# Attention scores of a decoder layer from two float32r parts instead of three bfloat16 parts, two heads on the two halves of TensorE's rows

## The diff under test

q and k are cut into two parts of 12 bits instead of three bfloat16 parts, kept as float32. The parts are made with a multiplication by 4097 and two subtractions: two VectorE operations and one GpSimd operation per piece, where two ScalarE casts and two VectorE subtractions stood. Three part products (high·high, high·low, low·high) take 48 rows. Heads 0 and 1 of a group lie on rows 0 to 47, heads 2 and 3 on rows 64 to 111, and the score and unit matmuls read their operands as float32r. Successive units alternate between the two halves; the two matmuls of one exponential pair lie on different halves as well. All units of a layer have the same width (512 columns in "s", 402 in "c", the last ones overlapping). The minus maximum takes two rows instead of three and four row transfers instead of three. GpSimd sets the whole K tile to one at the start of the layer, where three rows of it were set at the start of the slots. Single tensors take the place of one arena.

```diff
-ROWS = 6 * DH
-MROWS = 3
-Q_PARTS = (0, 0, 0, 1, 1, 2)
-K_PARTS = (0, 1, 2, 0, 1, 0)
+HALF = 64
+NPAIR = HG // 2
+ROWS = 3 * DH
+MROWS = 2
+CUT = 4097.0
+Q_PARTS = (0, 0, 1)
+K_PARTS = (0, 1, 0)
+LOADS = 2 * len(K_PARTS)
...
-        KA, a = carve(0, [HG, N], BF16)
-        KB, a = carve(a, [HG, N], BF16)
-        Q, a = carve(a, [NCH, HG, CH], BF16)
+        KA = stage.enter_context(nc.sbuf_tensor("KA", [P, NPAIR, N], F32))
+        KB = stage.enter_context(nc.sbuf_tensor("KB", [P, NPAIR, N], F32))
+        Q = stage.enter_context(nc.sbuf_tensor("Q", [P, NCH, NPAIR, CH], F32))
...
@@ split, GpSimd
+                    pool.memset(KA[:, :, :], 1.0).then_inc(ka1_s, 1)
+                    def low_part(j):
+                        pool.wait_ge(p2_s, j + 1)
+                        pool.tensor_tensor(PRT[:, j % 4, 1, 0:size], F[:, j % 2, 0:size],
+                                           PRT[:, j % 4, 0, 0:size], ALU.subtract).then_inc(p3_s, 1)
@@ split, VectorE
-                            dve.tensor_tensor(R[:, j % 2, 0:size], F[:, j % 2, 0:size],
-                                              PRT[:, j % 4, 0, 0:size], ALU.subtract).then_inc(r1_s, 1)
+                            dve.scalar_tensor_tensor(R[:, j % 2, 0:size], F[:, j % 2, 0:size], CUT,
+                                                     F[:, j % 2, 0:size], ALU.mult, ALU.subtract).then_inc(r1_s, 1)
-                        dve.tensor_tensor(PRT[:, j % 4, 2, 0:size], R[:, j % 2, 0:size],
-                                          PRT[:, j % 4, 1, 0:size], ALU.subtract).then_inc(p3_s, 1)
+                        dve.scalar_tensor_tensor(PRT[:, j % 4, 0, 0:size], F[:, j % 2, 0:size], CUT,
+                                                 R[:, j % 2, 0:size], ALU.mult, ALU.subtract).then_inc(p2_s, 1)
@@ split, ScalarE
-                        act.activation(PRT[:, j % 4, 1, 0:size], R[:, j % 2, 0:size], ACT.Copy).then_inc(p2_s, 1)
-                        act.activation(PRT[:, j % 4, 0, 0:size], F[:, j % 2, 0:size], ACT.Copy).then_inc(p1_s, 1)
@@ slots
-            quarter = [keys * i // 4 for i in range(5)]
+            quarter = keys // 4 + keys % 4 % 2 + (keys // 4 + keys % 4 % 2) % 2
+            quarters = [min(quarter * i, keys - quarter) for i in range(4)]
+            def unit_of(n):
+                n %= UNITS
+                return n % 2, n // 32, n // 8 % 4, n // 2 % 4
...
@@ slots, TensorE, a unit
-                            head, tile, k = n % UNITS // 16, n % 16 // 4, n % 4
+                            half, pair, tile, k = unit_of(n)
...
-                            lo, hi = quarter[k], quarter[k + 1]
-                            pe.matmul(bank[:, 0:hi - lo], Q[0:ROWS, q % NCH, head, tile * P:(tile + 1) * P],
-                                      source[0:ROWS, head, lo:hi], start=True, stop=True).then_inc(mx_s, 1)
+                            lo, at = quarters[k], half * HALF
+                            pe.matmul(bank[:, 0:quarter],
+                                      Q[at:at + ROWS, q % NCH, pair, tile * P:(tile + 1) * P].bitcast(F32R),
+                                      source[at:at + ROWS, pair, lo:lo + quarter].bitcast(F32R),
+                                      start=True, stop=True).then_inc(mx_s, 1)
@@ slots, TensorE, scores
-                        for h in (2 * pair, 2 * pair + 1):
-                            mm = pe.matmul(PS[0:rows, h, :], KA[0:ROWS + MROWS, h, kt * P:kt * P + rows],
-                                           Q[0:ROWS + MROWS, c, h, :], start=True, stop=True)
+                        for half in range(2):
+                            r = slice(half * HALF, half * HALF + ROWS + MROWS)
+                            mm = pe.matmul(PS[0:rows, 2 * pair + half, :],
+                                           KA[r, pair, kt * P:kt * P + rows].bitcast(F32R),
+                                           Q[r, c, pair, :].bitcast(F32R), start=True, stop=True)
```

More of the change, by code:

```diff
@@ L16 @@
 F32 = mybir.dt.float32
-BF16 = mybir.dt.bfloat16
+F32R = mybir.dt.float32r
 ALU = mybir.AluOpType
@@ L48 @@
 R1V, R2V, R2O, R3V, R3O, RG1, RBE1, RG2, RBE2 = range(9)
+CROSS_STATS = (0, 1, 3, 5)
 def build(nc, x, ctxT, wpack, wkv, we, wg, bcols, brows, bg, bexp, out):
@@ L76, in build, with carve @@
         rstd = sb("rstd", [P, NT])
-        ones = sb("ones", [P, NT])
+        cuts = sb("cuts", [P, NT])
         CTXO = sb("CTXO", [P, NT, D])
         ctxT_sb = CTXO[:, :, :].rearrange("p t d -> p (t d)")[:, 0:2 * CTX].rearrange("p (c t) -> p c t", c=2)
[L81 to L86, removed]
+        rs = sb("rs", [P, 2])
+        nmax = sb("nmax", [P, 2])
+        nbias = sb("nbias", [P, 2])
+        rr = sb("rr", [P, 2])
+        stage = ExitStack()
+        def carve(at, shape):
+            words = 1
             for d in shape:
-                n *= d
-            words = n * (2 if dt == BF16 else 4) // 4
-            assert at + words <= ARENA, (at, words)
+                words *= d
+            assert at + words <= arena.shape[1], (at, words)
             v = arena[:, at:at + words]
-            if dt == BF16:
-                v = v.bitcast(BF16)
             names = "abcd"[:len(shape)]
@@ L186, in _ @@
                 pool.memset(ident[:, :], 0.0).then_inc(const_rdy, 1)
-                pool.memset(identb[:, :], 0.0).then_inc(const_rdy, 1)
                 pool.memset(mhalf[:, :], -0.5).then_inc(const_rdy, 1)
[L189 to L193, removed]
+                pool.memset(cuts[:, :], CUT).then_inc(const_rdy, 1)
+                pool.wait_ge(const_rdy, 3)
+                pool.affine_select(out=ident[:, :], in_=ident[:, :], compare_op=ALU.not_equal, fill=1.0,
+                                   base=0, pattern=[[-1, P]], channel_multiplier=1).then_inc(const_rdy, 1)
                 for g in range(NCH):
@@ L345, in _ @@
             def _(pe):
-                pe.wait_ge(const_rdy, 6)
+                pe.wait_ge(const_rdy, 4)
                 def unit(u):
@@ L431, in _ @@
                 tile(NT - 1, 1, False, False, True)
-        KA, a = carve(0, [HG, N], BF16)
-        KB, a = carve(a, [HG, N], BF16)
-        Q, a = carve(a, [NCH, HG, CH], BF16)
-        V, a = carve(a, [NT, D])
-        VG, a = carve(a, [NT, HG, 2 * DH])
+        stage.close()
+        KA = stage.enter_context(nc.sbuf_tensor("KA", [P, NPAIR, N], F32))
+        KB = stage.enter_context(nc.sbuf_tensor("KB", [P, NPAIR, N], F32))
+        Q = stage.enter_context(nc.sbuf_tensor("Q", [P, NCH, NPAIR, CH], F32))
+        arena = stage.enter_context(nc.sbuf_tensor("arena_h", [P, 14200], F32))
+        V, a = carve(0, [NT, D])
+        VG, a = carve(a, [NT, HG, 2 * DH])
+        mxs, a = carve(a, [2, 16, 4])
+        nm, a = carve(a, [16])
+        nt, a = carve(a, [16])
+        nu, a = carve(a, [16])
+        mparts, a = carve(a, [8, 16])
+        rc, a = carve(a, [4, HG])
+        mrow, a = carve(a, [P])
+        warm, a = carve(a, [2])
         p_at = a
@@ L517, in heads_layer @@
             split = [u for u in units if u[0] in "KQ"]
-            pe_s, act_s, dve_s, stat_s, mv_s, var_s, rstd_s, h_s, p1_s, r1_s, p2_s, p3_s, one_s = (
-                sname(n) for n in ("pe", "act", "dve", "stat", "mv", "var", "rstd", "h", "p1", "r1",
-                                   "p2", "p3", "one"))
+            pe_s, act_s, dve_s, stat_s, mv_s, var_s, rstd_s, h_s, r1_s, p2_s, p3_s, one_s, ka1_s = (
+                sname(n) for n in ("pe", "act", "dve", "stat", "mv", "var", "rstd", "h", "r1",
+                                   "p2", "p3", "one", "ka_one"))
             st_s = [sname(f"st{i}") for i in range(4)]
@@ L531, in stored, with heads_of, load_k, load_q @@
                     sp.wait_ge(st_s[i % 4], 16 * (i // 4 + 1))
-            def load_k(sp, g, to, lo, hi, loaded, blocks=range(6)):
+            def heads_of(scr, part, g, half):
+                first = (g * HG + half * NPAIR) * DH
+                return scr[part, first:first + NPAIR * DH, :].rearrange("(h d) t -> d h t", h=NPAIR)
+            def load_k(sp, g, to, lo, hi, loaded, blocks=range(LOADS)):
                 for b in blocks:
[L536 to L541, removed]
-                for b in blocks:
[L543 to L546, removed]
+                    half, b = divmod(b, len(K_PARTS))
+                    at = half * HALF + b * DH
+                    sp.dma_start(to[at:at + DH, :, lo:hi],
+                                 heads_of(kscr, K_PARTS[b], g, half)[:, :, lo:hi]).then_inc(loaded, 16)
+            def load_q(sp, g, c, blocks=range(LOADS)):
+                for b in blocks:
+                    half, b = divmod(b, len(Q_PARTS))
+                    at = half * HALF + b * DH
+                    sp.dma_start(Q[at:at + DH, c],
+                                 heads_of(qscr, Q_PARTS[b], g, half)[:, :, c * CH:(c + 1) * CH]
+                                 ).then_inc(q_in[c], 16)
             def emptied(u):
@@ L577, in _, with deviation @@
                 def _(pool):
```

(57 more changed lines are left out.)

70 lines of the change are left out of this document (23 added, 47 removed).

## What the kernel has to compute

```python
def _L0_xattn_ref(x, y, Wq, bq, Wkv, bkv, Wo, bo):      # y: 1601 tokens of width 192, h = 16, dh = 16
    q = (jnp.einsum('bld,ed->ble', x, Wq) + bq).reshape(b, l, h, dh)
    kv = (jnp.einsum('bmc,ec->bme', y, Wkv) + bkv).reshape(b, m, h, 2 * dh)
    k, v = (kv[..., :dh], kv[..., dh:])
    att = jax.nn.softmax(jnp.einsum('blhd,bmhd->blmh', q, k) * scale, axis=2)
    out = jnp.einsum('blmh,bmhd->blhd', att, v).reshape(b, l, d)
    return jnp.einsum('bld,ed->ble', out, Wo) + bo

def _L0_ffn_ref(x, ...):                                # 16 heads over the 2048 tokens, then experts
    ...
    scores = jnp.einsum('bqhd,bkhd->bhqk', q, k) / jnp.sqrt(jnp.float32(Dh))
    attn = jax.nn.softmax(scores, axis=-1)
    ctx = jnp.einsum('bhqk,bkhd->bqhd', attn, v).reshape(B, S, D)
    ...

x = x + _L0_attn_ref(_layernorm(x), ...)
x = x + _L0_xattn_ref(_layernorm(x), ctx_768, ...)
x = x + _L0_ffn_ref(_layernorm(x), ...)
```

## Where the time went without the edit

| | us |
|---|---|
| measured, median of 3 runs | 2024.59 (2021.75 to 2025.65) |
| profiled execution, span | 2021.5 |
| PE busy | 1956.3 (97%) |
| DVE busy | 1485.2 (73%) |
| ACT busy | 1102.7 (55%) |
| unit matmuls, L1003 / unit reductions, L910 | 664.8 / 1178.6 |
| score matmuls, L1030 / exponentials, L967 | 557.3 / 899.7 |
| products with V, L1047 | 496.6 |

### Profiler output for the unedited kernel

One profiled execution on the slowest core, in us unless ns is written; L12 is line 12 of the kernel. 1 busy time (PEld: TensorE's weight loads), 2 busy tenths in 40 slices (PEclk: granted clock), 3 DMA queues, 4 the chain that ended last, 5 costly groups with the idle time before them and its releaser, 6 DMA issues. The chain is left out here.

```text
span 2021.5 us, 28688 instructions
## 1 busy us (share of the span) xinstructions
PE 1956.3 (97%) x9860; PEld 780.3 (39%) x9860; DVE 1485.2 (73%) x2786; ACT 1102.7 (55%) x1294; POOL 162.5 (8%) x330
## 2 busy tenths in 40 slices
PE   7999999899999999999988999999999999999798
PEld 3766764233333333333353233333323333324444
DVE  2323225888888888888168999999989999962867
ACT  2121225166766666767761566666666766776111
POOL 1000001400000000000004000000000000001511
PEclk9999999599999999999996899999999999999899
DMA  4000003420130120110055030230023011001000
GB/s 145 0 0 0 0 0 93 100 34 9 33 42 9 35 42 9 21 21 1 1 133 86 1 40 17 39 42 9 9 41 40 9 25 25 1 1 42 0 16 27
DMA packets 52857, 60.61 MB, mean 30 GB/s; under 512 B 10728, under 2 KB 46064, under 8 KB 52592
## 3 DMA queue, kind: packets, MB, share of 16 engines
q1 hardware_dynamic: 52720, 58.80, 14.7%
HBM read 44.39 MB, written 13.99 MB: 29 GB/s over the span
## 5 line engine op out<-in xcount | busy, mean ns | idle before, releaser
L910 DVE TENSOR_REDUCE arena<-PS 128x1 f32<-128x512 f32 (+2 forms) x2048 | 1178.6, 628 | 137.2 <-PE PS L1003 132.7
L967 ACT ACTIVATE arena<-PS 128x1024 f32<-128x1024 f32 (+1 forms) x928 | 899.7, 1021 | 386.8 <-PE PS L1030 383.4
L1003 PE MATMUL PS<-arena 96*128 96x512 bf16 (+2 forms) x2048 | 664.8, 374 | 10.1 <-PEq L555 5.4
L1030 PE MATMUL PS<-arena 99*128 99x512 bf16 (+1 forms) x1856 | 557.3, 383 | 8.1 <-issue 6.7
L1047 PE MATMUL PS<-arena 128*32 128x512 f32 (+1 forms) x3712 | 496.6, 607 | 1.0 <-ACT arena L967 1.0
L1003 PEld LDWEIGHTS PS<-arena 96*128 96x128 bf16 x2048 | 185.0, 97 | 615.4 <-DVE arena L910 467.4
L1030 PEld LDWEIGHTS PS<-arena 99*128 99x128 bf16 (+1 forms) x1856 | 177.8, 99 | 194.3 <-ACT arena L967 40.6
L1047 PEld LDWEIGHTS PS<-arena 128*32 128x32 f32 (+1 forms) x3712 | 73.2, 108 | 164.3 <-issue 153.1
L378 PE MATMUL PS<-arena 128*128 128x512 f32 x256 | 120.0, 593 | 0.0
L1407 PE MATMUL PS<-arena 128*128 128x512 f32 x256 | 114.8, 602 | 0.0
L400 PE MATMUL PS<-arena 128*128 128x256 f32 x512 | 113.1, 379 | 0.0
(11 more groups left out here) (135 smaller groups left out, 981.7 us busy)
## 6 DMA issues: line engine op xcount, KB each, us to landing
arena<-c_q_parts SPq DMA_DIRECT2D x96, 64.0 KB, 2.9
arena<-s_k_parts SPq DMA_DIRECT2D x24, 256.0 KB, 9.0
arena<-s_q_parts SPq DMA_DIRECT2D x96, 64.0 KB, 5.2
arena<-s_k_parts SPq DMA_DIRECT2D x48, 128.0 KB, 4.8
arena<-c_k_parts SPq DMA_DIRECT2D x24, 200.1 KB, 6.9
c_q_parts<-arena SPq DMA_DIRECT2D x8, 384.0 KB, 4.4
s_k_parts<-arena SPq DMA_DIRECT2D x8, 384.0 KB, 2.6
s_q_parts<-arena SPq DMA_DIRECT2D x8, 384.0 KB, 5.9
```

The costliest lines, as they stand in the source:

```text
L910: dve.tensor_reduce(mxs[:, slot, n % UNITS // 4, n % 4:n % 4 + 1], bank[:, 0:size], AX.X, ALU.max).then_inc(md_s, 1)
L967: act.activation(PX[0:rows, i % 2, 2 * pair:2 * pair + 2, :], PS[0:rows, 2 * pair:2 * pair + 2, :], ACT.Exp, scale=DH ** -0.5).then_inc(ex ...
L1003: pe.matmul(bank[:, 0:hi - lo], Q[0:ROWS, q % NCH, head, tile * P:(tile + 1) * P], source[0:ROWS, head, lo:hi], start=True, stop=True).the ...
L1030: mm = pe.matmul(PS[0:rows, h, :], KA[0:ROWS + MROWS, h, kt * P:kt * P + rows], Q[0:ROWS + MROWS, c, h, :], start=True, stop=True)
```

## Timing with the edit

Run time went up by 1.2%.

The changed kernel takes 2049.26 us (median of 4 runs, 2043.9 to 2054.03) against 2024.78 us before: slower by 24.5 us, ratio 1.0122 with a 95% interval of 1.0103 to 1.0141. The profiled executions are 2042.0 and 2021.5 us long, so 20.5 us of the difference can be followed in them.

The account below looks back on a forecast made before the run. TensorE was taken as the bound, then VectorE's reductions; slots could save 68 + 76 = 144 us at most, less a third for ring, turns and order, giving 95 us and a forecast of 1930 us, range 1885 to 2035 us.

Parts of the forecast that it names:

- TensorE is the bound, and then no longer.: Self-layer slots of 2.91 us: TensorE practically never idle before; after the change it needs about 2.4 us.
- Float32r streams at the bfloat16 pace, and halves overlap in part.: Unit and score matmuls: with half of the pairs overlapping, they fall from about 1.8 to 1.0 to 1.4 us a slot.
- VectorE then binds, at 2.62 us a slot in the self layer and 2.54 us in the cross layer; a third off for the ring and the order.: Slots: at best 0.29 us (self) and 0.4 us (cross) less each; bank ring, turns and order cut 144 us to 95 us.
- 144 us at most.: Slots of both layers: some 235 in self and 190 in cross gain, 68 + 76 us at most.
- the 110 pairs: Cross layer: at most 110 pairs of exponentials fit 300 us, put at near 2.9 us a slot.
- The cutting moves, worth a few us either way.: Cut of q and k: moves from ScalarE to GpSimd, with the K fill earlier; a few us either way.
- The way to the slower side that was named,: Unit and score matmuls: float32r streams like float32, 3.6 us a slot instead of 1.8, about 2,780 us; slower overall 0.18.

## Looking back

### Why the prediction was wrong

The forecast was 1930 us (1885 to 2035), faster with a chance of 0.78. The kernel took 2049.3 us and is 24.5 us slower. **The main cause:** once TensorE's load was gone, the slots were set not by VectorE's reductions but by a closed loop (bank freed, weight load and matmul of a unit, 1.00 us of products, weight load and matmul of the next unit, reduction), and float32r made that loop longer, since each of its two uncovered weight loads takes 0.18 us instead of 0.10 us. In the cross layer, where the loop was as long as the slot already before, this cost 21 us; in the self layer, where TensorE had been the bound, 26 us were still gained; and a cut of q and k that had become serial cost 25 us more. With only the unit matmuls turned to bfloat16 reads, which makes their loads 94 ns, the kernel took 1960.3 us, 89 us less than the changed one and 64 us less than the one before.

- **"TensorE is the bound, and then no longer."** Right for the self layer: before, it had no idle time in the slots and no unit waited for a bank; afterwards the load of the third unit waited for one in each slot. For the cross layer it was half of the truth: TensorE was full, but the loop through the banks also took the whole 2.82 us of a slot, so that a lighter TensorE alone could give next to nothing there. The run with short loads shows it: the cross slot was 2.78 us.
- **"Float32r streams at the bfloat16 pace, and halves overlap in part."** Right. From the weight load of a 512-column unit to the products behind it passed 0.42 us as float32r, 0.18 of it the load, and 0.33 us as bfloat16, 0.09 of it the load: 0.24 us are left in both. With the heads of a pair on one half, the way from the products to the second unit's matmul grew from 0.81 to 1.04 us. The Trainium skill says in "TensorE: Matmul & The Clock Gate", Part 3 on packing small matmuls, that matmuls on different row groups run at the same time; the 0.23 us agree with that. But this overlap was worth next to nothing in a usual slot: with pairs on one half a chunk took 39.0 us in the cross layer and 44.2 us in the self layer, against 38.9 and 44.0 us.
- **"VectorE then binds, at 2.62 us a slot in the self layer and 2.54 us in the cross layer; a third off for the ring and the order."** This is the step that failed. VectorE never bound. In the self layer the loop was 2.69 us, against a slot of 2.83 us before: 26 us saved in all, where about 45 us (two thirds of 68) had been counted. In the cross layer it was 2.97 us against 2.82 us: 21 us lost, where 51 us of gain had been counted. Idle time of VectorE was in the rows before the change, 29 us in 300 us of the self layer, and was read as waiting for a full TensorE alone, and a third off was put on top for the ring without a price for its parts. In the cross layer the idle time was the loop's as well. After the change, the reductions still queued when the bank comes free cover 1.79 us in the self layer, of a way of 2.0 us, and 1.45 us in the cross layer, of a way of 1.9 us. A lighter TensorE shortens none of the parts of this way, and its rest cannot be taken as a percentage.
- **The length of a weight load was put at nothing.** Rows of the kernel before had it: a load of 128 columns took 97 ns as bfloat16 and 190 ns as float32. That float32r would load like float32 and not like bfloat16 only the changed kernel shows. The loads overlap other matmuls nearly everywhere, except behind a wait on a bank and behind the products, the two places that are on the loop. That this is what matters is shown by the run with short loads: 2.5 us less a chunk in the cross layer, 2.8 us in the self layer, where 13 and 16 times 0.18 us (two loads, each 0.09 us shorter) make 2.3 and 2.9 us.
- **"144 us at most."** In the self layer this part of the sum was sound: 68 us were counted as the most, and with short loads, when VectorE did bind, the slots took 71.5 us less than before (652.8 against 724.3 us). In the cross layer 76 us were counted, and even with short loads 14.7 us came (577.4 against 592.1 us). The cross slots were divided out correctly by 102, but the 110 pairs named beside it are no count of slots: 300 us over 110 would be 2.73 us and not 2.9.
- **"The cutting moves, worth a few us either way."** Wrong: 25 us more before the slots of the two layers. The three operations had become one loop with one piece in it, 3.46 us a piece instead of about 1.8 us. With VectorE's order turned so that two pieces are in flight, a piece took 2.45 us and the kernel 2042.8 us; with the low part on VectorE as well, 2.06 us and 2031.0 us, and 22 of the 25 us were gone from the two stretches. The steps were cheap one by one (0.69, 0.69, 0.69 and 1.27 us), which may be why they were passed over.
- **The way to the slower side that was named,** float32r at the pace of float32, with 2,780 us, did not occur. The kernel became slower by a way that was not named.

What stays open: the length of the products was not varied, so their place in the loop is read from the timelines, where the parts add up to the slot within 0.01 us. No run had bfloat16 loads and the serial cut mended together. Why the last 3.5 us of the cuts were lost was not tried, nor the first slots of the cross layer (the first chunk took 39.9 us, 1.0 us more than a usual one, against 37.7 us and 0.3 us before); the clock was still at its 1.2 GHz level when those slots began, up to about 424 us where it had been up to 408 us.

### What to carry to other kernels

Before taking load off a full engine, follow one turn of the ring that feeds the next engine and add up its parts: reduction, wait, weight load, whatever stands in the fixed order between, and the first matmul's latency. If that way is longer than the work queued behind the freed bank, the second engine will not fill up, and what counts is latency on that way. If the parts already add up to the present slot, less load on the full engine gives nothing there. A format that streams as fast can still load its weights more slowly, and that shows exactly where a load stands behind a wait. A chain of cheap steps over three engines is to be checked for how many pieces are in flight, not for the sum of its steps.

### What the runs showed of the hardware

- A weight load of 128 columns took 184 to 192 ns as float32r and 94 to 99 ns as bfloat16, the latter also when it read every second 16-bit value.
- GpSimd and VectorE stopped each other in the cut: VectorE's two-operand operation went from 0.69 to 1.64 us when it began during GpSimd's subtraction, and that from 1.27 to 1.65 us when it began during one of VectorE's; the one that had begun first kept its length. The Trainium skill, in "SBUF — State Buffer", "Who interferes with whom", says that a VectorE instruction with two SBUF inputs contends with a GpSimd instruction that reads SBUF, and calls the shared ports an exclusive lock; VectorE's operation ended 0.55 us behind GpSimd's, which agrees with that, and on VectorE alone none was stretched.
- TensorE's clock can stay at the 1.2 GHz level for long though the engine's records are busy without a gap: with the heads of a pair on one half it did so from about 765 to 885 us after an idle gap of some 3 us, while the changed kernel came back within 20 us of a like gap. The runs of the kernel with pairs on one half spread from 2110.6 to 2198.5 us. What decides it was not tried.
